# Masking the scores of two images by the bias of the exponential instead of by products into the score banks

**Trace summary.** One profiled execution on the slowest core, in us unless ns is written; L12 is line 12 of the kernel. 1 busy time (PEld: TensorE's weight loads), 2 busy tenths in 40 slices (PEclk: granted clock), 3 DMA queues, 4 the chain that ended last, 5 costly groups with the idle time before them and its releaser, 6 DMA issues.

```text
span 387.5 us, 8448 instructions
## 1 busy us (share of the span) xinstructions
PE 362.9 (94%) x3408; PEld 307.9 (79%) x3408; DVE 249.1 (64%) x486; ACT 146.6 (38%) x254; POOL 210.1 (54%) x195
## 2 busy tenths in 40 slices
PE   5889799678989999999999999999999999999996
PEld 4678677546757878898888888888888888888886
DVE  0567359986889795686756475474556556465564
ACT  1223335422664352634344244334324334333221
POOL 1639717988374264829556456545635644662321
PEclk9999969865999999999999999999999999999999
DMA  7921303013101006012022102103210000000012
GB/s 211 347 76 36 104 3 83 2 30 85 30 26 33 3 0 217 2 55 84 26 61 77 29 30 81 55 0 83 54 29 1 2 1 3 0 0 3 0 42 69
DMA packets 11387, 20.07 MB, mean 52 GB/s; under 512 B 1394, under 2 KB 3668, under 8 KB 11348
## 3 DMA queue, kind: packets, MB, share of 16 engines
q1 hardware_dynamic: 11348, 19.53, 16.7%
HBM read 18.47 MB, written 1.05 MB: 50 GB/s over the span
## 4 chain that ended last, share of the span: by engine, by line
PE 76%; DVE 9%; POOL 4%; issue 3%; SPq 2%; ACT 2%; DMA 2%; DVEq 0%; ACTq 0%
PE bank L430 9%; PE bank L431 9%; PE bank L432 9%; PE scores L430 6%; PE scores L431 6%; PE scores L432 6%; PE bank L463 5%; PE bank L465 5%; PE bank L464 5%; PE scores L464 3%; PE scores L463 3%; PE scores L465 3%; PE scores L571 3%; DMA raw<-in_x 2%; PE bank L511 1%
## 5 line engine op out<-in xcount | busy, mean ns | idle before, releaser
L783 POOL TENSOR_TENSOR halves<-first,halves 128x512 fp32r<-128x512 f32 x63 | 83.3, 1325 | 114.6 <-ACT halves L715 99.7
L709 ACT ACTIVATE first<-first 128x512 f32<-128x512 f32 x64 | 40.4, 632 | 132.5 <-DVE first L949 132.5
L430 PE MATMUL bank<-xh,whi 128*128 128x512 f32 x160 | 64.5, 403 | 1.1 <-DVE first L954 0.6
L773 POOL TENSOR_TENSOR wlo<-raw,whi 128x512 fp32r<-128x512 f32 x48 | 63.4, 1328 | 1.8 <-ACT whi L694 1.8
L949 DVE TENSOR_SCALAR first<-bank,bias 128x512 f32<-128x512 f32 x40 | 30.0, 750 | 52.2 <-PE bank L432 52.2
L431 PE MATMUL bank<-xl,whi 128*128 128x512 f32 x160 | 63.1, 394 | 0.0
L432 PE MATMUL bank<-xh,wlo 128*128 128x512 f32 x160 | 62.6, 392 | 0.0
L715 ACT CAST halves<-first 128x512 fp32r<-128x512 f32 x64 | 39.5, 619 | 24.0 <-DVE first L962 12.3
L962 DVE SCALAR_TENSOR_TENSOR first<-first 128x512 f32<-128x512 f32 x64 | 46.2, 721 | 1.4 <-DVE first L954 0.5
L463 PE MATMUL bank<-whi,halves 128*128 128x256 f32 x152 | 43.2, 284 | 0.5 <-POOL halves L783 0.5
L465 PE MATMUL bank<-whi,halves 128*128 128x256 f32 x152 | 43.0, 283 | 0.0
(11 more groups left out here) (141 smaller groups left out, 726.0 us busy)
## 6 DMA issues: line engine op xcount, KB each, us to landing
raw<-in_wffn SPq DMA_DIRECT2D x40, 256.0 KB, 2.7
raw<-in_x SPq DMA_DIRECT2D x7, 384.0 KB, 6.4
raw<-in_wffn SPq DMA_DIRECT2D x8, 260.0 KB, 2.8
out<-h SPq DMA_DIRECT2D x8, 128.0 KB, 1.8
second<-in_wtok SPq DMA_DIRECT2D x3, 256.0 KB, 3.9
raw<-in_wqkv SPq DMA_DIRECT2D x1, 768.0 KB, 7.8
raw<-in_x SPq DMA_DIRECT2D x3, 128.0 KB, 2.8
wo<-in_wo SPq DMA_DIRECT2D x1, 256.0 KB, 6.4
```

The costliest lines, as they stand in the source:

```text
L430: nc.tensor.matmul(dst, wh, xhi, start=first, stop=False)
L709: nc.scalar.activation(swish[:, at % 2], gate[:, at % 2], ACT.Silu, scale=ALPHA)\
L773: nc.gpsimd.tensor_tensor(wlo[e % 2][:, cols], source_of(e, k), whi[e % 2][:, cols].bitcast(F32), ALU.subtract).then_inc(wlo_ready, 1)
L783: nc.gpsimd.tensor_tensor(al[:, at % 4], act[:, at % 2], ah[:, at % 4].bitcast(F32), ALU.subtract).then_inc(al_ready, 1)
```

**Starting point.**

| | before |
|---|---|
| time, median of 3 | 390.75 us |
| the profiled execution: its own time, its span | 389.32 us, 387.5 us |
| TensorE busy (matmul) | 362.9 us, 94% |
| VectorE busy | 249.1 us, 64% |
| ScalarE busy | 146.6 us, 38% |
| GpSimd busy | 210.1 us, 54% |
| chain that ended last, whole span: TensorE, VectorE, GpSimd | 76%, 9%, 4% |
| TensorE's granted clock, slices from 68 to 97 us | 0.8, 0.6, 0.5 of full speed |
| a product of an expert's gate or up on the chain at 95.5 us, at 97.9 us | 0.43 us, 0.23 us |

**Computes.**

```python
q_rope = _apply_rope(q, sin, cos)
k_rope = _apply_rope(k, sin, cos)
att_num = jnp.exp(jnp.einsum('bhqd,bhkd->bhqk', q_rope, k_rope) * scale)
att_den = jnp.sum(jnp.exp(jnp.einsum('bhqd,bhkd->bhqk', q, k) * scale), axis=-1, keepdims=True)
att = att_num / att_den
y = jnp.einsum('bhqk,bhkd->bhqd', att, v)
```

**Patch.** The four products into the banks, their operand and its load are gone; each small product starts its own part of a bank. The exponential becomes two operations, one for each image of a pair: each reads the 512 elements whose column belongs to that image (runs of 16 columns), and adds a bias per partition that is 0 where the row's token is of the same image and -1e30 where it isn't. The two columns of bias come with the constants that are loaded anyway. The order of the jobs on each engine is kept.

```diff
-            sp.dma_start(apart[:], A_apart).then_inc(apart_in, 16)
...
                     quiet(job, 4)
-                    if at == 0:
-                        pe.wait_ge(apart_in, 16)
-                    else:
+                    if at:
                         pe.wait_ge(mix_read, at)
-                    for i in range(4):
-                        nc.tensor.matmul(scores[:, i, 0:2 * P], apart[:, 0:P], apart[:, P:3 * P], start=True, stop=False)
...
                                     last = nc.tensor.matmul(scores[32 * j:32 * j + 32, i, col:col + 64],
                                                             l[rows, c, cols], r[rows, c, :, cols],
-                                                            start=False, stop=kind_col > 0 and c == DK - 1)
+                                                            start=True, stop=True)
...
                     act_eng.wait_ge(scored, at + 1)
-                    nc.scalar.activation(e_sb[:], scores[:, :, 0:256].rearrange("p i (y n) -> p i y n", y=2),
-                                         ACT.Exp, scale=SCALE).then_inc(exped, 1)
+                    if at == 0:
+                        act_eng.wait_ge(const_in, 16)
+                    e_of, s_of = (a.rearrange("p i (g b s) -> p i g b s", b=2, s=SEQ)
+                                  for a in (e_sb[:].rearrange("p i y n -> p i (y n)"), scores[:, :, 0:256]))
+                    for image in range(2):
+                        last = nc.scalar.activation(e_of[:, :, :, image], s_of[:, :, :, image], ACT.Exp, scale=SCALE,
+                                                    bias=const[:, C_APART + image:C_APART + image + 1])
+                    last.then_inc(exped, 1)
...
+    for image in range(2):
+        c[:, C_APART + image] = np.where(p % 32 // SEQ == image, 0.0, -1e30)
```

More of the change, by code:

```diff
@@ L13 @@
 F32R = mybir.dt.float32r
-BF16 = mybir.dt.bfloat16
 IMAGES, CH, IMG, PS = 64, 3, 64, 16
@@ L43 @@
 C_ID, C_EVEN, C_ODD, C_COS, C_SIN, C_TRI = 0, 128, 129, 130, 146, 162
-C_COLS = C_TRI + EXPERTS * EXPERTS
+C_APART = C_TRI + EXPERTS * EXPERTS
+C_COLS = C_APART + 2
 def chunk(half, c, what):
@@ L175, in build @@
 def build(nc, A_x, A_wtok, A_tokb, A_pos, A_wqkv, A_wo, A_gamma, A_beta, A_rw, A_rb, A_wffn, A_bdown, A_const,
-          A_apart, out):
+          out):
     pe_order, dve_order, act_order, gp_order = tensor_order(), vector_order(), scalar_order(), pool_order()
@@ L221, in build @@
         even, odd = const[:, C_EVEN:C_EVEN + 1], const[:, C_ODD:C_ODD + 1]
-        apart = sb("apart", [2, P + 2 * P], BF16)
         pos = sb("pos", [P, D])
@@ L292, in build @@
         const_in, rows_in, wqkv_in, small_in = (sem(n) for n in ("const_in", "rows_in", "wqkv_in", "small_in"))
-        apart_in = sem("apart_in")
         first_in = [sem(f"first_in{c}") for c in range(FK // 2)]
@@ L777, in _ @@
                     flat = equal.rearrange("p (t n) -> p t n", t=TPH)
-                    before = const[:, C_TRI:C_COLS].unsqueeze(1).broadcast_to([P, TPH, EXPERTS * EXPERTS])
+                    before = const[:, C_TRI:C_APART].unsqueeze(1).broadcast_to([P, TPH, EXPERTS * EXPERTS])
                     link(nc.gpsimd.tensor_tensor(flat, flat, before, ALU.mult))
@@ L982, in constants @@
     e = np.arange(EXPERTS)
-    c[:, C_TRI:] = (e[None, :] < e[:, None]).reshape(1, -1)
+    c[:, C_TRI:C_APART] = (e[None, :] < e[:, None]).reshape(1, -1)
+    for image in range(2):
+        c[:, C_APART + image] = np.where(p % 32 // SEQ == image, 0.0, -1e30)
     return c
@@ L989 @@
            L0_ffn_down_proj_bias):
-    import ml_dtypes
     import concourse.bacc as bacc
@@ L1009 @@
     wffn = np.concatenate([gub, gu.reshape(EXPERTS, P, -1), down.reshape(EXPERTS, P, -1)], axis=2)
-    apart = np.zeros((2, 3 * P), np.float32)
-    for image in range(2):
-        apart[image, 0:P] = np.arange(P) % 32 // SEQ == image
-        apart[image, P:] = np.where(np.arange(2 * P) % 32 // SEQ == image, 0.0, -1e30)
     rw = np.zeros((P, DK, P), np.float32)
@@ L1027 @@
         "rb": np.asarray(L0_ffn_router_bias), "wffn": wffn, "bdown": bdown,
-        "const": constants(), "apart": apart.astype(ml_dtypes.bfloat16),
+        "const": constants(),
     }
```

**Estimate beforehand.** TensorE was taken to bound the kernel from about 91 us on, and before that to alternate with VectorE. 3.6 us from the products less 0.7 us for the split exponential gave 2.9 us: 387.8 us, 385.3 to 390.4 us 8 times in 10.

**Outcome.** New time over old: 0.990, so faster.

| | before | after |
|---|---|---|
| time, median (4 runs each, side by side) | 391.16 us (390.52 to 392.68) | 387.42 us (387.13 to 388.70) |
| ratio, 95% interval | | 0.990 (0.9866 to 0.9933) |
| the profiled execution: its own time, its span | 389.32 us, 387.5 us | 388.70 us, 386.9 us |
| TensorE busy (matmul) | 362.9 us | 358.2 us |
| ScalarE busy | 146.6 us | 148.6 us |

The kernel after is 3.7 us faster. The two profiled executions differ by only 0.6 us: the one of before is faster than all four timed beside the kernel after, the one of after is the slowest of its kernel. So the two traces show where the work stands, and the size of the effect has to come from the timed runs.

A forecast was written before the change was run, and what follows sets the result against it.

The forecast's parts named there:

- The products' term: Four products removed a tile: 4.2 us at six tiles on the chain, less about 0.1 us each, leaves 3.6 us.
- the prediction's other way: Granted clock before the expert's products could rise later: costs 4.8 us, about 392.7 us; slower by over 0.5%: 0.08.
- The split exponential, 0.7 us: ScalarE's exponential in two: 0.24 us more a tile, on or near the chain at tiles 1, 4, 6; 0.7 us lost.
- The load: The load of the four products' operand, which goes away: small, counted for nothing.

**Why the prediction was right in its total and wrong in its sum.**

**The main cause.** The kernel is faster because the four products of every tile are gone from TensorE. With them gone and the exponential left as one operation (and the scores not masked) the kernel took 387.15 us, against 390.94 us for the kernel before beside it; with the split exponential alone, the products kept, it took 390.94 us against 390.94 us. But the gain is not the time of their columns added up. With everything as after the change, and 12 tiny products put ahead of TensorE's first job, where it is idle, so that tile 5's instructions stand at their old places in TensorE's stream again, the kernel took 389.97 us: by the medians about 2.5 of the 3.7 us were lost though no column came back. The ratio to the kernel before was 0.9972 (0.9936 to 1.0008) there and 0.990 (0.9866 to 0.9933) for the change itself; the two intervals only just miss each other, so how much was lost is uncertain. The columns alone are worth something too: with the four products kept but cut from 256 to 16 columns, and the scores not masked, the kernel took 389.67 us against 390.97 us, with a ratio of 0.9942 (0.9913 to 0.9971).

**Total: right.** 387.8 us was predicted, 387.42 us measured: a gain of 2.9 us was forecast, and one of 3.7 us came. That the sum came so near is in part luck: its largest term has the right size, but not as the sum that it was worked out from, and the 0.7 us taken off for the split exponential is not seen.

**The products' term, 3.6 us: its size was right (3.8 us measured), its sum over the tiles was wrong.** The prediction added 0.54 to 0.96 us for each of six tiles as separate gains, less 0.1 us each; that deduction is of the right size at tiles 0 and 7, where 0.59 + 1.40 us became 1.46 and 1.47 us. Leaving the products out at tiles 5 to 7 only gave 0.6 us, where their rows promised 2.1 us; leaving them out at tiles 0 to 4 only gave 0.6 us as well. Three things stood in the way:

- At tiles 0, 1 and 4 little of the gain arrives. In the trace with all products gone and one exponential, the first score product began at 39.97 us and the projection ahead of tile 5 at 88.76 us, 48.79 us later; in the kernel before it was 49.21 us (39.61 to 88.82). Of the 2.1 us of these three tiles 0.4 us arrived there, and none in the trace of the kernel after (50.04 us, with the copy of 1.43 us in it). Tile 0 gave 0.54 us. Tile 1 gave nothing, as it took 2.62 us from its first product to the exponential against 2.42 us before, with a pause of 0.41 us. Tile 4 gave 0.85 us, and most of it was lost behind it, where VectorE's copy took 1.07 us in place of 0.30 us.
- At tiles 5 and 6 a pause of TensorE stands where the columns were. With the products gone at tiles 5 to 7 only, it stood still for 0.73 us near the end of tile 5's small products. With the products kept but cut to 16 columns it stood still for 1.03 us at tile 6, where the kernel before had 0.53 us, and the tile was not shorter at all (3.00 us against 2.86 us). From the projection ahead of tile 5 to its exponential the kernel before took 5.57 us, these two kernels 5.55 and 5.58 us, and the kernel after 4.41 us. In the kernel after the score bursts of both tiles run through; a pause of 0.45 us stands in the next burst of tile 6, off the chain of waits. The pauses sit at a place of the instruction stream: the three traced kernels with as many instructions as before up to there have the one at tile 6 at the same record, six from the end, and the 12 tiny products brought pauses back at tiles 5 and 6 (0.48 and 1.03 us). How long a pause is varies: with the four products whole it was 0.53 us in the kernel before and 0.78 us in the kernel with the split exponential besides. The prediction passed over the "issue" gap of the kernel before at tile 6 and took TensorE's time there for its columns alone.
- TensorE does not bound everything from 91 us on, as the prediction had it. Between 107 and 122 us it stood idle for 2.0 us in the trace of the kernel before and for 2.5 us in that of the kernel after; 0.9 us and 1.6 us of this were waits for VectorE. So not all that tile 6 gave up was kept.

**The clock: the prediction's other way had the wrong sign.** It feared that half clock would last longer with less work in front. In the traces it ended 7.7 us after the projection ahead of tile 5 in the kernel before, 5.8 us after it in the kernel after, and 3.9 us after it with all products gone and one exponential. A product of the experts took 0.43 us there and 0.23 us behind it, so the earlier rise is worth about half the difference, 0.9 and 1.9 us, as an estimate from these rows. In all four traces without any of the products it ended 3.9 to 6.2 us after that projection, in all six with products at some tile 7.6 to 9.6 us after it. The times of the executions of one kernel go with the clock. Among 29 of the kernel before, those with a mean granted clock of 0.955 to 0.956 had a median of 392.1 us, at 0.959 to 0.960 391.1 us, at 0.964 to 0.968 389.5 us. The kernel after and its twin with the load put back had 387.5 us over five executions at 0.963 to 0.964. So about 2 us of the gain are there at equal clock, and the rest goes with the higher clock, which was 0.970 in the median of the twin and 0.960 in the kernel before. But a high mean clock is not enough: the kernel with the products left out at tiles 0 to 4 only had a median clock of 0.969 and took 390.36 us. In its trace the clock stayed full around 50 us, where the trace of the kernel before had half clock, and was half until 9.1 us after the projection ahead of tile 5. In the kernel with the 12 tiny products the median was 391.2 us at 0.960 to 0.961 and 387.7 us at 0.969 and above.

The stretch from the projection ahead of tile 5 to tile 7's exponential, in all ten traces, shows both. The last column takes off half of the time at half clock; it is an estimate. The pauses named are those in the scores of tiles 5 and 6.

| kernel | products at tiles 5 to 7 | pauses | stretch | of it at half clock | as if at full clock |
|---|---|---|---|---|---|
| before | whole | tile 6 | 33.99 us | 7.7 us | 30.1 us |
| products kept, exponential split | whole | tile 6 | 34.49 us | 8.2 us | 30.4 us |
| products gone at tiles 0 to 4 | whole | none | 34.37 us | 9.1 us | 29.8 us |
| before, stream shifted by 52 tiny products | whole | none | 33.65 us | 7.6 us | 29.9 us |
| products of 16 columns | 16 columns | tiles 5, 6 | 34.66 us | 9.6 us | 29.9 us |
| products gone at tiles 5 to 7 | none | tile 5 | 34.05 us | 8.3 us | 29.9 us |
| after, stream shifted by 12 tiny products | none | tiles 5, 6 | 32.51 us | 4.8 us | 30.1 us |
| after | none | none | 32.29 us | 5.8 us | 29.4 us |
| after, load put back | none | none | 32.45 us | 6.2 us | 29.4 us |
| products gone, one exponential | none | none | 31.60 us | 3.9 us | 29.6 us |

The three kernels with neither products nor pauses are the shortest at equal clock; with the products alone or the pauses alone it is 0.2 to 0.7 us longer. These are single traces and small differences, so the order is an indication and no proof. From tile 7's exponential to the end the traces of before and after take 264.7 and 264.6 us: nothing more is gained or lost there.

**The split exponential, 0.7 us: not seen, and not excluded.** A pair takes 1.27 us where one took 1.03 us, so the 0.24 us a tile were right, by two errors that cancel: a single operation took 684 ns, not the 632 ns of the row that was taken, and the two overlap by 0.10 us (2 x 0.684 - 1.27), which the prediction left out. With the split alone the time didn't move, but the interval (-1.0 to +1.1 us) has room for 0.7 us. At tile 2, for one, VectorE's sum over the exponential began at 60.25 us in the kernel before and at 60.35 us after; it came behind VectorE's own work, while the exponential had begun at 58.19 and at 57.34 us. The page "ScalarE: Activation LUTs" of the Trainium skill, section "What ACT_TABLE_LOAD costs", has 186 ns + 0.833 ns an element and about 93 ns more for a bias per partition, and an overlap of about 93 ns for back-to-back operations. By that an operation would take 706 ns here, as an estimate from the page's figures. The trace has 684 ns for it, 3% less, and agrees on the overlap.

**The load: right.** With the operand's load and TensorE's wait on it put back the kernel took 387.58 us, against 387.42 us for the kernel after.

**Open.** That the pauses keep the clock low for longer is argued, not shown: the executions above 389 us of the kernel with the 12 tiny products were not traced, and the one traced, with both pauses, took 387.38 us. It had made up for them ahead of tile 5, where it was 1.7 us faster than the traced execution of the kernel after. Nor does a shift alone help: with 52 tiny products ahead of the kernel before, the pause left tile 6's scores, and the time was 391.15 us against 390.87 us. How the 3.7 us divide between columns, pauses and clock is not settled beyond the estimates above.

**What to carry to other kernels.**

Before you count the columns of small products as a gain, look for "issue" gaps within their bursts: here fewer columns gave a longer pause at two tiles (none before and 0.57 us after the cut, 0.53 and 1.03 us), and where the bursts stood in the instruction stream moved the time as well as the columns did. Test parts of a change together as well as alone: here two parts gave 0.6 us each and the whole 3.8 us. And where two profiled executions differ by 0.6 us and the medians by 3.7 us, compare their clock and one chance meeting of engines before you explain the difference.

**What the runs showed of the hardware.**

- Bursts of small products stood still for 0.2 to 1.0 us in these traces with no wait that the profile shows, and their place fits TensorE's supply of instructions. The profile of the kernel before has 27 instruction transfers of 0.44 MB together on one queue; the DMA view of the kernel before, 107.4 to 107.8 us, shows one that falls together with the start of tile 6's burst (packets, MB, share):

```profile
q8 instruction: 1, 0.02, 14.6%
```

  The pause follows within the same burst and ends at 109.98 us. In the kernel after such a transfer stands between 108.3 and 108.5 us, and the pause in tile 6's next burst ends at 110.99 us: 2.3 to 2.7 us from transfer to end of the pause in both (the transfer of before lies between 107.5 and 107.7 us). That the burst had used up its instructions is the reading that fits the pauses in these traces; no row shows the wait by name.
- A copy of 128x256 elements on VectorE took 0.29 us, and 1.43 us when it met GpSimd's subtraction, after a difference of 0.09 us in its start. The Trainium skill, "SBUF — State Buffer", section "Who interferes with whom", says that such a copy can need the port pair that VectorE shares with GpSimd, and that whoever comes second waits for the whole instruction of the other. The trace agrees: the copy ended 0.14 us behind GpSimd's operation.
- An exponential of 512 elements with a bias per partition took 684 ns on ScalarE, reading the score banks in runs of 16 columns, where another function on as many elements took 632 ns; which of the differences costs the 52 ns no run separates.
